# Latent attention: the order of its parts alternates between even and odd slots, and the query copies move to VectorE

### Which function is being tuned?

```python
q_hk = (hidden_q @ Wq.T).reshape(b, s, H, K)                 # H = 16 heads
q_big = jnp.einsum('bshk,hkq->bshq', q_hk, w_kc_q)
kv_rope = kv_c * cos[None] + _rotate_half(kv_c) * sin[None]  # 64 features
q_r = jnp.einsum('bshq,hqr->bhsr', q_big, W_qr)
k_r = jnp.einsum('bld,hdr->bhlr', kv_rope, W_kr)
scores = jnp.einsum('bhsr,bhlr->bhsl', q_r, k_r)
attn = jax.nn.softmax(scores, axis=-1)
ctx_c = jnp.einsum('bhsl,bld->bhsd', attn, kv_rope)
ctx_lat = jnp.einsum('bhsd,hkd->bshk', ctx_c, w_kc_kv)
out = ctx_lat.reshape(b, s, H * K) @ Wo.T
```

### What was edited?

In latent_fills and in the loops of TensorE, ScalarE and VectorE two slots now form a unit. In an even slot TensorE does output, query, turn, values, scores; in an odd slot scores, values, turn, output, the transposes of the next input, query. The scores of n+2 and n+3 so follow each other. TURN1_AT goes from 4 to 5. The query copies of the loop leave ScalarE for VectorE (a new function `latent_query` there); those of the first eight items, ahead of the loop, stay. VectorE goes through two items per turn: both maxima, then the side work of that turn, the scale of the first, the copies of two queries, and the scale of the second. ScalarE has the copy of the values ahead of that of the probabilities in odd slots. No arithmetic changes.

```diff
--- before.py
+++ after.py
@@ -116,7 +116,7 @@
 PAIRS1 = NH // 2
 ITEMS1 = NB * PAIRS1
 Q_AHEAD = PAIRS1
-TURN1_AT = 4
+TURN1_AT = 5
 
 
 def latent_fills():
@@ -126,18 +126,16 @@
              (2, "s", 0, 1), (7, "turn", 0, 0), (6, "kr", 1, 0)]
     order += [(4 + i % 2, "q", 0, i) for i in range(4, PAIRS1)]
     for n in range(ITEMS1 + 2):
...
+        query = [(6, "q", (n + Q_AHEAD) // PAIRS1, n % PAIRS1)] if n + Q_AHEAD < ITEMS1 else []
...
+        if n % 2 == 0:
+            order += output + query + probs + values + scores
+        else:
+            order += scores + values + probs + output + turned + query
     return order
 
 
@@ -953,14 +951,14 @@
             for m in range(6, PAIRS1):
                 query_out(m)
             for n in range(ITEMS1 + 1):
+                if n % 2:
+                    outputs_out(n - 1)
                 if n < ITEMS1:
                     turned_out(n)
-                if n:
+                if n and n % 2 == 0:
                     outputs_out(n - 1)
                 if n % PAIRS1 == TURN1_AT and n // PAIRS1 + 1 < NB:
                     latent_turned(n // PAIRS1 + 1)
-                if n + Q_AHEAD < ITEMS1:
-                    query_out(n + Q_AHEAD)
                 if n + 2 < ITEMS1:
                     exponents(n + 2)
                 if n == ITEMS1 - 1:
@@ -1345,22 +1343,39 @@
                 dve.tensor_tensor(rows, rows, DEN1[:, n % 2, :].unsqueeze(2).to_broadcast([P, 4, S]), ALU.mult) \
                     .then_inc(probs_scaled, 1)
 
+            def latent_query(m):
+
+                b, i = m // PAIRS1, m % PAIRS1
+                bank, value = fill_at("latent", "q", b, i)
+                dve.wait_ge(filled[bank], value)
+                dve.tensor_copy(qT1[:, m % (2 * PAIRS1), :], PS[:, bank, 0:S]).then_inc(drained[bank], 1)
+
             sequence()
             latent_maximum(0)
             latent_maximum(1)
             latent_scale(0)
             latent_scale(1)
-            for n in range(ITEMS1 + 2):
+            latent_query(Q_AHEAD)
+            for n in range(0, ITEMS1, 2):
                 b, p = n // PAIRS1, n % PAIRS1
+                ahead = n + Q_AHEAD + 1 < ITEMS1
                 if n + 2 < ITEMS1:
                     latent_maximum(n + 2)
-                    if p == TURN1_AT - 2 and b + 1 < NB:
-                        stats((b + 2) % NB)
-                    if p == TURN1_AT - 1 and b + 1 < NB:
-                        latent_next(b + 1)
+                    latent_maximum(n + 3)
+                if p == 0 and b:
+                    output("latent", b - 1, TG[:, 1:2])
+                if p == TURN1_AT - 1 and b + 1 < NB:
+                    latent_next(b + 1)
+                if n + 2 < ITEMS1:
                     latent_scale(n + 2)
-                if PAIRS1 <= n < ITEMS1 and p == 1:
-                    output("latent", b - 1, TG[:, 1:2])
+                if ahead:
+                    latent_query(n + Q_AHEAD + 1)
+                if p == TURN1_AT - 3 and b + 1 < NB:
+                    stats((b + 2) % NB)
+                if ahead and n + Q_AHEAD + 2 < ITEMS1:
+                    latent_query(n + Q_AHEAD + 2)
+                if n + 2 < ITEMS1:
+                    latent_scale(n + 3)
             sequence_end()
 
             def hidden_rows(g):
@@ -1870,18 +1885,30 @@
             for m in range(4, PAIRS1):
                 latent_query(m)
             for n in range(ITEMS1 + 2):
-                if n < ITEMS1:
-                    latent_turned(n)
-                if 1 <= n <= ITEMS1:
-                    latent_values(n - 1)
-                if n + 2 < ITEMS1:
-                    latent_scores(n + 2)
-                if n % PAIRS1 == TURN1_AT and n // PAIRS1 + 1 < NB:
-                    latent_turn(n // PAIRS1 + 1)
-                if n + Q_AHEAD < ITEMS1:
-                    latent_query(n + Q_AHEAD)
-                if n >= 2:
-                    latent_output(n - 2)
+                if n % 2 == 0:
+                    if n >= 2:
+                        latent_output(n - 2)
+                    if n + Q_AHEAD < ITEMS1:
+                        latent_query(n + Q_AHEAD)
+                    if n < ITEMS1:
+                        latent_turned(n)
+                    if 1 <= n <= ITEMS1:
+                        latent_values(n - 1)
+                    if n + 2 < ITEMS1:
+                        latent_scores(n + 2)
+                else:
+                    if n + 2 < ITEMS1:
+                        latent_scores(n + 2)
+                    if n <= ITEMS1:
+                        latent_values(n - 1)
+                    if n < ITEMS1:
+                        latent_turned(n)
+                    if n >= 2:
+                        latent_output(n - 2)
+                    if n % PAIRS1 == TURN1_AT and n // PAIRS1 + 1 < NB:
+                        latent_turn(n // PAIRS1 + 1)
+                    if n + Q_AHEAD < ITEMS1:
+                        latent_query(n + Q_AHEAD)
                 if n >= ITEMS1 - 1 and n < ITEMS1 + 1:
                     up1(n - ITEMS1 + 1)
 

```

More of the change, by code:

```diff
@@ L128, in latent_fills @@
     for n in range(ITEMS1 + 2):
-        if n < ITEMS1:
-            order.append((4, "t", n // PAIRS1, n % PAIRS1))
-        if 1 <= n <= ITEMS1:
-            order.append((6, "o", (n - 1) // PAIRS1, (n - 1) % PAIRS1))
-        if n + 2 < ITEMS1:
-            order.append((2 * (n % 2), "s", (n + 2) // PAIRS1, (n + 2) % PAIRS1))
-        if n % PAIRS1 == TURN1_AT and n // PAIRS1 + 1 < NB:
-            order.append((6, "turn", n // PAIRS1 + 1, 0))
-        if n + Q_AHEAD < ITEMS1:
-            order.append((6, "q", (n + Q_AHEAD) // PAIRS1, n % PAIRS1))
-        if n >= 2 and (n - 2) % PAIRS1 == 0:
-            order.append((7, "y", (n - 2) // PAIRS1, 0))
+        query = [(6, "q", (n + Q_AHEAD) // PAIRS1, n % PAIRS1)] if n + Q_AHEAD < ITEMS1 else []
+        probs = [(4, "t", n // PAIRS1, n % PAIRS1)] if n < ITEMS1 else []
+        values = [(6, "o", (n - 1) // PAIRS1, (n - 1) % PAIRS1)] if 1 <= n <= ITEMS1 else []
+        scores = [(2 * (n % 2), "s", (n + 2) // PAIRS1, (n + 2) % PAIRS1)] if n + 2 < ITEMS1 else []
+        output = [(7, "y", (n - 2) // PAIRS1, 0)] if n >= 2 and (n - 2) % PAIRS1 == 0 else []
+        turned = [(6, "turn", n // PAIRS1 + 1, 0)] if n % PAIRS1 == TURN1_AT and n // PAIRS1 + 1 < NB else []
+        if n % 2 == 0:
+            order += output + query + probs + values + scores
+        else:
+            order += scores + values + probs + output + turned + query
     return order
```

### What does the profiler show before the change?

How to read it: one execution, slowest core, us unless ns; L and a number is a source line. 1 busy time by engine, 2 the same in 40 slices (tenths; PEclk the granted TensorE clock), 3 DMA queues, 4 the chain that set the end, 5 groups by cost and what they waited for, 6 DMA issues and landing times.

```text
span 794.5 us, 13200 instructions
## 1 busy us (share of the span) xinstructions
PE 744.3 (94%) x4754; PEld 590.5 (74%) x4754; DVE 503.2 (63%) x1171; ACT 353.5 (44%) x1178; POOL 190.7 (24%) x230
## 2 busy tenths in 40 slices
PE   6999999999999999989999798999988999999986
PEld 3678888888888888867767565687766777777763
DVE  5758355975895554455656856333578887776863
ACT  2221112111111101376666465422498887877861
POOL 0000013000000000000000996034444455645110
PEclk9999999999999999999999899999999999999999
DMA  8855200000003000300000003000222263676200
GB/s 234 306 187 177 66 1 1 1 0 1 1 1 110 0 1 1 123 27 1 2 1 1 1 1 64 11 1 11 67 80 66 73 80 103 112 111 117 80 16 26
DMA packets 53408, 44.95 MB, mean 57 GB/s; under 512 B 6640, under 2 KB 48608, under 8 KB 53216
## 3 DMA queue, kind: packets, MB, share of 16 engines
q1 hardware_dynamic: 53344, 44.11, 21.7%
HBM read 37.94 MB, written 6.16 MB: 56 GB/s over the span
## 4 chain that ended last, share of the span: by engine, by line
PE 73%; DVE 9%; ACT 8%; issue 4%; DMA 2%; POOL 2%; SPq 2%; ACTq 0%; POOLq 0%; DVEq 0%
PE PS L1674 22%; PE PS L1700 11%; PE PS L1763 4%; PE PS L1928 3%; ACT arena L928 3%; PE PS L1839 3%; PE PS L1779 3%; PE PS L1822 2%; PE PS L1795 2%; ACT arena L998 2%; PE PS L1807 2%; PE PS L1954 2%; PE PS L1854 2%; PE PS L1905 2%; PE PS L2017 2%
## 5 line engine op out<-in xcount | busy, mean ns | idle before, releaser
L808 ACT ACTIVATE arena<-PS 128x256 f32<-128x256 f32 (+3 forms) x192 | 102.4, 563 | 72.4 <-PE PS L1763 37.7
L622 POOL TENSOR_TENSOR RS<-MV,eps 128x2 f32<-128x2 f32 x32 | 6.2, 195 | 526.4 <-DVE MV L1109 449.7
L998 ACT ACTIVATE arena<-PS,W_d 128x256 f32<-128x256 f32 (+1 forms) x256 | 111.2, 459 | 9.5 <-DVE W_d L1390 7.3
L868 ACT ACTIVATE tanh_g<-PS 128x512 f32<-128x512 f32 x48 | 28.7, 597 | 169.6 <-PE PS L1674 169.6
L1674 PE MATMUL PS<-XT,W_g 128*128 128x256 f32 (+1 forms) x400 | 97.2, 385 | 0.0
L1674 PE MATMUL PS<-XT,W_u 128*128 128x256 f32 (+1 forms) x400 | 94.8, 379 | 0.0
L1700 PE MATMUL PS<-W_d,mlp_tmp 128*128 128x256 f32 (+1 forms) x400 | 93.9, 380 | 0.0
L1674 PEld LDWEIGHTS PS<-XT,W_u 128*128 128x128 f32 (+1 forms) x400 | 75.3, 189 | 11.0
L1700 PEld LDWEIGHTS PS<-W_d,mlp_tmp 128*128 128x128 f32 (+1 forms) x400 | 75.6, 190 | 10.3
L1674 PEld LDWEIGHTS PS<-XT,W_g 128*128 128x128 f32 (+1 forms) x400 | 75.0, 192 | 10.6 <-issue 0.8
L928 ACT ACTIVATE arena<-PS,arena 128x256 f32<-128x256 f32 x128 | 58.7, 476 | 15.0 <-DVE arena L1336 12.9
(11 more groups left out here) (230 smaller groups left out, 1347.7 us busy)
## 6 DMA issues: line engine op xcount, KB each, us to landing
NW<-scratch SPq DMA_DIRECT2D x64, 64.0 KB, 2.4
PM<-scratch SPq DMA_DIRECT2D x64, 64.0 KB, 2.4
W_d<-in_w_d SPq DMA_DIRECT2D x1, 3072.0 KB, 10.5
scratch<-W_d SPq DMA_DIRECT2D x14, 192.0 KB, 3.1
arena<-in_wq SPq DMA_DIRECT2D x4, 512.0 KB, 7.3
arena<-in_wo1T SPq DMA_DIRECT2D x4, 512.0 KB, 10.1
W_g<-in_w_g SPq DMA_DIRECT2D x2, 1024.0 KB, 13.4
W_u<-in_w_u SPq DMA_DIRECT2D x2, 1024.0 KB, 15.2
```

The costliest lines, as they stand in the source:

```text
L808: last = act.activation(dst, src, ACT.Copy)
L998: last = act.activation(PL[:, n % 2, k * S:k * S + w], PS[:, bank + x, i * S:i * S + w], ACT.Exp, bias=NML[:, n % 2, k:k + 1], accum_out=D ...
```

### How fast was the old version?

| | |
|---|---|
| runs | 800.61, 796.29, 797.12 us |
| median | 797.12 us |
| span of the profiled execution | 794.5 us |
| TensorE matmuls busy | 744.3 us (94%) |
| VectorE busy | 503.2 us (63%) |
| ScalarE busy | 353.5 us (44%) |
| GpSimd busy | 190.7 us (24%) |

### What was expected?

TensorE was taken to bound the steady slots, with surplus at changes of shape. Terms -0.8-0.85-0.85-2.5-1.2 (batches 0 to 3, tail) sum to -6.2 us; 794.5-6.2+2.6 = 790.9, range 787 to 793.

### What happened to the run time?

Faster: a run takes 0.74% less time than it did.

| | before | after |
|---|---|---|
| time, median (lowest to highest, runs) | 797.12 (795.62 to 800.75, 9) us | 791.49 (789.11 to 795.08, 9) us |
| ratio after/before, 95% interval | | 0.9926 [0.9902, 0.9951] |
| span of the profiled execution | 794.5 us | 793.3 us |

The change takes 5.6 us, 0.7%. The forecast was 790.9. The profiled execution of after is the slowest of its nine, so its span says little; the stretches inside it say more. In every run with both numbers the time is 1.7 to 2.0 us over the span, so before's profiled execution took some 796.3 us, 0.8 under its median; the 2.6 that the prediction adds to the span are these two together.

A forecast was written before the change was run, and what follows sets the result against it.

The forecast's parts named there:

- the signs that were named: Trace marks of success: scores about 1.9 to 2.0 us, pair 9.4, batch 1 about 39.6, batch 3 near 31.5.
- Steady pair: Two slots on TensorE: four changes of shape instead of six, 9.72 to 9.37 us, 0.35 less.
- Rival B: Scores no cheaper back to back, or scores to values costs 0.39: gain only 3.0 us, 794.1; chance 0.12.
- The copy: VectorE's new query copy out of PSUM: estimated 0.42 us, upper end 0.68, hidden behind TensorE's work at either.
- Slot 1: Start of batch 0: without an output item TensorE waits for ScalarE's copy, +0.6 us once; batch 0 nets -0.8.
- Batch 1: Pairs save 1.4 us; the residual add delays the first pair's second query, net +0.55; together -0.85.
- Batch 3: Batch without queries: second maximum runs beside first exponents, pair 7.65 us; 29.0 to 26.5 without stops, -2.5.
- Batch 2: Same as the batch before it: pairs save 1.4 us, residual add costs +0.55 in the first pair, -0.85.
- The stops: TensorE waits caused by GpSimd stretching VectorE operations: change kept at 0, bounds -4 and +5 us.
- C: VectorE's query copies wait behind a stretched multiply, adding one stop of 5.2 us: -1.0, 796.1; chance 0.10.
- D: Same place, two stops more, copies behind multiplies outlasting their cover: +4.2 us, 801.3, slower; chance 0.08.
- Behind the phase: After latent attention: later work unchanged, GpSimd's side work still 8 us early, so the gain passes to the end.

The follow-up runs named there:

- e1: Before with only the loop's query copies moved from ScalarE to VectorE, behind the maximum of the same slot: 797.86 us, 0.9993 of before.
- e2: After with the query copies put back on ScalarE, the new order kept: 789.61 us, 0.9911 of before.
- e3: After with values ahead of scores in odd slots, so two scores items never follow each other: 795.63 us, 0.9975 of before.
- Quiet: Before and after with GpSimd's sign operations cut to two columns each, leaving out most of that work: 786.99 and 781.00 us.
- e5: Before with GpSimd's sign operations cut to two columns each, work left out: 786.99 us, 0.9885 of before.
- e6: After with GpSimd's sign operations cut to two columns each, work left out: 781.00 us, 0.9806 of before.
- e8: After with GpSimd's sign operations moved earlier, behind the normalisations of batch 1's and batch 2's inputs: 790.66 us, 0.9917 of before.
- e4: After with VectorE's second maximum moved behind the first multiply: 807.84 us, 1.0121 of before.
- e11: Before with GpSimd's sign operations cut into pieces of 352 columns: 791.68 us, 0.9931 of before.
- e10: After with query copies on ScalarE and GpSimd's sign operations cut into pieces of 352 columns: 792.10 us, 0.9934 of before.
- e12: After with query copies on ScalarE, GpSimd's sign operations moved earlier and cut into pieces of 352 columns: 781.31 us, 0.9800 of before.
- e7: Before with GpSimd's sign operations moved earlier, behind the normalisations of batch 1's and batch 2's inputs: 795.44 us, 0.9963 of before.

### Why was the prediction right?

The time, 791.5 for 790.9, is closer than the parts. The mechanism, fewer changes of shape on TensorE, holds: e1 and e2 leave no other source of the steady gain, and e3 takes a part of it back. But the phase moved by -6.8 us without the stops and by -5.2 with them, where -6.2 was forecast, and the errors below cancel in part. Of the signs that were named, the pair and the scores came as they should; batch 1 came to 40.0 for 39.6 and batch 3 to 33.9 for 31.5.

**Steady pair, -0.35: right.** 9.38 measured, 9.37 forecast. Some of its terms were off and cancel. Scores to values costs 0.15 (1.01 for the values), not the 0.20 that had no row; the turn behind values takes 1.02, not 1.07; and the odd slot's query takes 0.07 more. For a change of shape the traces give 0.15 to 0.20 us each, as the earlier trace rows did. The plain rate was read from the earlier trace rows as eight queries; its 16 records are four queries, 0.91 each with the tail of the last, and the reading holds, since after's five take 4.48, 0.86 more. Rival B, a scores item that gets no cheaper back to back, is out: 1.93 for two, and e3 loses it again.

**The copy, 0.42: right**, 423 ns over 24, also behind stretched multiplies. The trace agrees with what the Trainium skill states ("SBUF — State Buffer", Who interferes with whom), that a VectorE instruction with at most one SBUF input, outside the 2-port modes, does not contend with GpSimd: the copies read PSUM and were 0.41 to 0.42 in each of the places above.

**Slot 1, +0.6:** TensorE waited 0.66 for ScalarE's copy. That batch 0 came to -0.91 for -0.8 is luck in part. From its first turn to that of batch 1 the new order makes seven outputs and the old one six, 0.86 us that the sum did not have; and before had waited twice for the same copies, 0.53 us each, which it did not have either; the two nearly cancel.

**Batch 1, -0.85 forecast, -0.52 measured: half right.** The query at 389.34 starts 1.71 behind the output at 387.63, where 0.86 is usual: 0.85 late as forecast (the trace calls 0.61 of it idle). But that output itself starts 1.10 behind the query at 386.53, 0.17 late, and the turn behind follows 0.10 late, in each first pair. These 0.27 are most of the 0.33 that are missing, and the prediction did not have them.

**Batch 3, -2.5: the difference right by two levels that were wrong.** I put it at 29.0 before and 26.5 after, without stops. Quiet, it is 31.53 and 28.89. Of before's 34.22 I had taken 5.2 for the stop and the slow clock, but e5 keeps 2.06 of waiting for the residual add, which the stop had only covered; the stop costs 2.7 there. After, a pair is 7.93, not 7.65: scores, maximum, exponents and multiply still stand in line once a pair. And the first pair has the residual add on top, 0.94 of idle in e6 and in after. A step that waits for a stop's end may have a wait of its own under it, which the trace shows only when the stop is gone.

**Batch 2: -0.85 forecast, -1.43 quiet: one query was missed.** In even slots the query now stands ahead of the turn, so between the turns of 16 and 24 there are seven queries of 0.86 and no longer eight; without that the move is -0.57, that of batch 1. The eighth has gone ahead of the first turn: TensorE's run of queries there is 4.48 in after and 3.62 before, and the wait for ScalarE behind it fell from 1.21 to 0.35. It is done in a wait that was there anyway, 0.86 gained that the sum didn't have. In after:

```profile
337.07 4.48 PE L1778 MATMUL PS<-XT,NW 128*128 128x256 f32 x20
341.89 1.06 PE L1810 MATMUL PS<-ident,arena 128*128 128x128 f32 x8 [0.35 <-ACT arena L806]
```

**The stops, term 0: not told apart from 0.** Batch 2 moved by 0.9 more than quiet and batch 3 by 2.3 less, so in the profiled executions the term was +1.5; by the medians it is +0.4, with an interval that takes in both. I had kept the number of stops. Of the waits over 1 us that the quiet kernels do not have, or have shorter, before has three (3.63, 1.11 and 3.46) and after four (3.80, 1.40, 2.48 and 1.18); that GpSimd's start has shifted against VectorE's walk through the slots is my reading and not tested. One of the differences is none of the change's: the stop of 2.48 is followed by 1.6 us of slow items, and the one of 2.29 in its place in e3 by none.

**Rivals C and D** did not come true in after, since the multiplies of batch 2 that were stretched (3.42 at 463.46) cost 1.40 once and not a chain of waits. e8 shows the mechanism of C at 4.2 us, and e4 that of D: a copy behind one more operation makes the kernel slower than before.

**Behind the phase.** The phase is 5.2 us shorter and the medians differ by 5.6. From the first up item to the end of the span the five kernels with before's order took 285.7 to 291.4 us, the nine with the new one 289.3 to 293.3, one execution of each. The ranges overlap only by e11, and the top of each is a kernel with the pieces; without e10 and e11 they are 285.7 to 288.6 (four executions) and 289.3 to 292.1 (eight), which lie apart. The medians less the phase, 631.1 to 633.4 and 630.4 to 635.9 us for the same kernels, do overlap. Some difference comes without any change of code: between 30 and 60 us, ahead of all that was changed, the granted clock was 0.83 of full in after and e6 and 1.00 in before, e5 and e12. So a microsecond or two of the gain may well be given back behind the phase; no run was made to tell.

### What carries over to other kernels?

On a TensorE-bound stretch look at the order of items by the shape TensorE is set to, and put equal shapes side by side: here each change cost 0.15 to 0.20 us, and four in place of six in ten items took 3.5% off the pair. The copies that such an order needs go to an engine whose queue has nothing long ahead of them: the same copy was free on either engine, until something was stretched or placed ahead of it. When a stop seems to cost its whole length, take its cause away and time that: what was hidden under it stays.

### What did the runs show of the hardware that was not expected?

- The two instructions of a normalisation, 0.72 us alone, took 5.19 (after) and 7.24 beside GpSimd operations of 3.84 to 3.86 us, and 0.97 when these were cut into four. What counts is the length of one GpSimd operation, not GpSimd's load. The Trainium skill ("SBUF — State Buffer", Who interferes with whom) says that the one who has the shared ports holds them for a whole instruction; the ends in after (446.36 and 450.20 on GpSimd, 446.50 and 450.34 on VectorE) agree.
- It goes both ways. In e10 a piece of 352 columns of GpSimd's comparisons takes 1.15 to 1.23 us, and four of them 4.65 where the whole operation took 3.85: that much is the price of the cut. Where a multiply of VectorE is running when the piece starts, the piece takes up to 2.1 and ends about 1.0 behind the multiply (449.13 behind 448.10, 460.52 behind 459.49), so that four pieces took up to 5.57.
- ScalarE's exponents took 490 ns on the mean of 128 in after and 476 in before, the same instruction on the same data. The surplus is in the items of odd slots alone: 507 against 473 in even ones. With one maximum ahead (e4) it is gone, 472 in all, and with the copies on ScalarE (e2) the mean is 479; what these instructions share with VectorE's is not shown.
- What comes behind a stop is not told by its length. In after, behind the stops of 3.80 and 2.48 us, a query takes 2.08 and 16 matmuls of scores 2.89, where 1.09 and 2.00 are usual in the same view; the granted clock from 479.4 to 484.0 us was 0.63 of full, so part of it at the 1.2 GHz level. But e5 (first fence) and e7 (second) have the same stop of 2.06 before the same output:

```profile
474.99 1.10 PE L1824 MATMUL PS<-PM,arena 128*128 128x256 f32 x4 [2.06 <-DVE X L1330]
475.93 1.04 PE L1797 MATMUL PS<-ident,arena 128*128 128x128 f32 x8
```

```profile
480.34 1.35 PE L1831 MATMUL PS<-PM,arena 128*128 128x256 f32 x4 [2.06 <-DVE X L1337]
481.49 1.92 PE L1804 MATMUL PS<-ident,arena 128*128 128x128 f32 x8
```

In e5 the turn behind takes 1.04 at a granted clock of 1.00, in e7 1.92 at 0.57 (481.4 to 485.0 us). The stop of 2.29 in batch 3 of e3 is followed by items of the usual length too. Two executions with much the same stops differ by 1.6 us so; what decides it is not shown. Behind the stops of 0.6 to 1.4 us that stand by themselves in after, the items had their usual length.
